# Attention scores of two heads on TensorE's two row halves, row maxima of several heads per VectorE operation

### Which function is being tuned?

```python
B, T, E = x.shape                       # 4, 1024, 128
k = layernorm((x @ Wk.T).reshape(B, T, 16, 8), kln_g, kln_b) * E ** -0.25
q = layernorm((x @ Wq.T).reshape(B, T, 16, 8), qln_g, qln_b) * E ** -0.25
v = (x @ Wv.T).reshape(B, T, 16, 8)
dot = einsum('bihd,bjhd->bhij', q, k)
att = softmax(where(causal, -inf, dot), axis=-1)
x = layernorm(x + einsum('bhij,bjhd->bihd', att, v).reshape(B, T, E) @ Wo.T + bo)
# ... router, top 8 of 160 experts, shared expert, second layernorm
```

### What does the change do?

`q6` loses its zeros: two heads of a pair share 128 partitions, and each matmul reads one half of the rows. `score_pair` issues two heads' tiles one after the other on the two halves, into two banks. `score_group` does so with the blocks: even heads go to one bank and odd heads to the other of a slot, with one pair of heads in it or, for blocks up to 256 columns, both; the causal mask is added by four half-row matmuls. `take` reduces a slot's 2 or 4 heads at once, 20 times a unit. There are two slots of two banks (`RING`), which the turned outputs and guards now share; a table made when the program is built gives each its slot and what it waits for.

```diff
-            q6 = [asb(f"q6_{g}", [P, GH, SEQ], BF16) for g in range(GROUPS)]
+            q6 = [asb(f"q6_{g}", [P, GH // 2, SEQ], BF16) for g in range(GROUPS)]
...
-                    pool.memset(q6[c - CPB][:, :, :], 0.0).then_inc(cleared, 1)
-                    pool.memset(k6[c - CPB][:, :, :], 0.0).then_inc(cleared, 1)
...
-        ps_top = [ps(f"ps_top{n}", [P, CH]) for n in range(BANKS)]
+        ps_top = [ps(f"ps_top{n}", [P, 2, CH]) for n in range(RING)]
         ps_s = [ps(f"ps_s{n}", [P, CH]) for n in range(BANKS)]
         ps_o = ps("ps_o", [P, CH])
-        ps_turn = ps("ps_turn", [P, CT, P])
...
-        blocks = [(h, i, j0) for h in range(GH) for i in range(KT) for j0 in range(0, (i + 1) * P, CH)]
+        groups = []
+        for i in range(KT):
+            for j0 in range(0, (i + 1) * P, CH):
+                w = min(CH, (i + 1) * P - j0)
+                groups += [(i, j0, w, pairs) for pairs in ([(0, 1)] if 2 * w <= CH else [(0,), (1,)])]
...
-                nc.vector.reduce_max(top[:, h, col:col + 1], ps_top[n % BANKS][:, 0:w], AX.X).then_inc(top_taken, 1)
+                to = top[:, :, col].rearrange("p (q e) -> p e q", e=2)[:, :, pairs[0]:pairs[0] + many]
+                nc.vector.reduce_max(to, ps_top[slot][:, :, 0:many * w].rearrange("p e (q w) -> p e q w", w=w), AX.X
+                                     ).then_inc(top_taken, 1)
...
-                done = nc.tensor.matmul(ps_top[n % BANKS][:, 0:w], q6[g][:, h, i * P:(i + 1) * P], k6[g][:, h // 2, j0:j0 + w],
-                                        start=True, stop=not diagonal)
-                if diagonal:
-                    done = nc.tensor.matmul(ps_top[n % BANKS][:, w - P:w], identb[:, :], maskq[:, :], start=False, stop=True)
+                for at, hp in enumerate(pairs):
+                    out = slice(at * w, (at + 1) * w)
+                    for e in range(2):
+                        half = slice(HALF * e, HALF * e + HROWS)
+                        done = nc.tensor.matmul(ps_top[slot][:, e, out], q6[g][half, hp, i * P:(i + 1) * P], k6[g][half, hp, j0:j0 + w],
+                                                start=True, stop=not diagonal)
+                    if diagonal:
+                        for n in range(2):
+                            for e in range(2):
+                                half = slice(HALF * e, HALF * (e + 1))
+                                done = nc.tensor.matmul(ps_top[slot][:, e, out.stop - P + HALF * n:out.stop], ident_of[n][half, :],
+                                                        mask_of[n][half, HALF * n:], start=False, stop=n == 1)
...
-            def score_tile(g, u, k):
+            def score_pair(g, u, k):
                 c, j, h = tiles[k]
                 n = columns(k)
-                pe.wait_ge(prob_ready, NE * u + k + 1)
-                nc.tensor.matmul(ps_s[k % BANKS][:, 0:n], k6[g][:, h // 2, j * P:(j + 1) * P],
-                                 q6[g][:, h, (c + 1) * CH - n:(c + 1) * CH], start=True, stop=True).then_inc(scores, 1)
+                pe.wait_ge(prob_ready, NE * u + k + 2)
+                for e in range(2):
+                    half = slice(HALF * e, HALF * e + HROWS)
+                    nc.tensor.matmul(ps_s[(k + e) % BANKS][:, 0:n], k6[g][half, h // 2, j * P:(j + 1) * P],
+                                     q6[g][half, h // 2, (c + 1) * CH - n:(c + 1) * CH], start=True, stop=True).then_inc(scores, 1)
...
+            def ring_free(b, need):
+                what, count = need
+                if what == "guard":
+                    pe.wait_ge(guard_kept, 2 * (attention_unit(b, count) + 2))
+                else:
+                    pe.wait_ge(top_taken, FIRST_TAKEN + TAKEN * b + count)
```

More of the change, by code:

```diff
@@ L40 @@
 BANKS = 3
+RING = 2
 EPS = 1e-5
@@ L440, in attend, with ring_turn, ring_guard @@
         identb = sb("identb", [P, P], BF16)
-        maskq = sb("maskq", [P, P], BF16)
-        ps_top = [ps(f"ps_top{n}", [P, CH]) for n in range(BANKS)]
+        ident_of = [sb(f"ident_half{n}", [P, P], BF16) for n in range(2)]
+        mask_of = [sb(f"mask_half{n}", [P, P], BF16) for n in range(2)]
+        ps_top = [ps(f"ps_top{n}", [P, 2, CH]) for n in range(RING)]
         ps_s = [ps(f"ps_s{n}", [P, CH]) for n in range(BANKS)]
         ps_o = ps("ps_o", [P, CH])
-        ps_turn = ps("ps_turn", [P, CT, P])
-        ps_guard = ps_turn[0:2 * GH, :, :].rearrange("p a e -> p (a e)").bitcast(BF16)
+        def ring_turn(slot):
+            return ps_top[slot][:, 0, :].rearrange("p (a e) -> p a e", e=P)
+        def ring_guard(slot):
+            return ps_top[slot][0:2 * GH, 0, :].bitcast(BF16)
         consts_ready = sem("consts_ready")
@@ L469, in attend @@
         xs_cleared = sem("xs_cleared")
-        FILLS = 2 + 1
+        FILLS = 1 + 12
         CLEAR = HALVES * STEPS * CT // UNITS
-        blocks = [(h, i, j0) for h in range(GH) for i in range(KT) for j0 in range(0, (i + 1) * P, CH)]
-        NB = len(blocks)
+        groups = []
[3 more added lines that the diff above has]
+                groups += [(i, j0, w, pairs) for pairs in ([(0, 1)] if 2 * w <= CH else [(0,), (1,)])]
+        NG = len(groups)
+        HALFG = NG // 2
         key_tiles = [[*range(CT * c, CT * (c + 1)), *range(CT * c)] for c in range(CPB)]
@@ L488, in columns @@
             return CH - P * max(0, j - CT * c)
[L492 to L495, removed]
+        pair_work = [columns(k) + P for k in range(0, NE, 2)]
+        order = [(1, n) for n in range(HALFG, NG)] + [(2, n) for n in range(HALFG)]
+        group_work = [P + len(groups[n][3]) * groups[n][2] for _, n in order]
@@ L496, in attend @@
+        beside = [[] for _ in range(NE // 2)]
         for at, item in enumerate(order):
-            share = sum(block_work[:at]) / sum(block_work)
-            beside[sum(sum(tile_work[:k + 1]) <= share * sum(tile_work) for k in range(NE))].append(item)
-        k_last = next(k for k in range(NE) if (1, NB - 1) in beside[k])
+            share = sum(group_work[:at]) / sum(group_work)
+            beside[sum(sum(pair_work[:k + 1]) <= share * sum(pair_work) for k in range(NE // 2))].append(item)
@@ L501, in attend, with turns_beside @@
+        k_last = 2 * next(k for k in range(NE // 2) if (1, NG - 1) in beside[k])
         K_KEEP, EARLY = C0 + GH + 2, 3
[L502 to L507, removed]
+        K_O1, K_O0, K_GUARD = 6, C0 + 12, max(k_last + 6, C0 + 16)
+        VALUES_AT = 4
+        def turns_beside(g, k, last):
+            found = [("group", ahead, n) for ahead, n in beside[k // 2] if not (last and g + ahead >= GROUPS)]
+            found += [("o", 1, 0)] if k == K_O1 else []
+            found += [("o", 0, 0)] if k == K_O0 else []
+            found += [("guard", 0, 0)] if k == K_GUARD and not (last and g == GROUPS - 1) else []
+            return found
@@ new lines, in attend, with ring_table @@
+        FIRST_TAKEN = NG + HALFG
+        FIRST_TURNS = NG + 1 + HALFG
+        def ring_table(last):
+            kinds, table, at = [("group", 0), ("group", 0)], {}, 0
+            for g in range(GROUPS):
+                for k in range(0, NE, 2):
+                    for n, (kind, _, _) in enumerate(turns_beside(g, k, last)):
+                        before = kinds[-2]
+                        slot = (FIRST_TURNS + len(kinds) - 2) % RING
+                        if before[0] == "guard":
+                            need = ("guard", before[1])
+                        else:
+                            need = ("taken", sum(one[0] != "guard" for one in kinds[2:-1]) if len(kinds) > 2 else -1)
+                        table[g, k, n] = slot, need
+                        kinds.append((kind, g))
+            table["end"] = (FIRST_TURNS + len(kinds) - 2) % RING, sum(one[0] != "guard" for one in kinds[2:])
+            return table
@@ L509, in place @@
+        ring = {last: ring_table(last) for last in (False, True)}
+        TAKEN = ring[False]["end"][1]
         def place(b, g, ahead):
@@ L523, in put_guard @@
                         n = part * GH + h
-                        sp.dma_start(q6[g][row:row + 1, h, :], guardT[n:n + 1, :]).then_inc(guard_loaded[g], 16)
+                        sp.dma_start(q6[g][row:row + 1, h // 2, :], guardT[n:n + 1, :]).then_inc(guard_loaded[g], 16)
             def batch(b, last):
@@ L593, in keep_o, with keep_guard, guard_slot @@
                 act.copy(oT[c][:, :], ps_o[:, :]).then_inc(o_kept, 1)
-            def keep_guard(u, half):
+            def keep_guard(u, half, slot):
                 act.wait_ge(guard_turned, u + 1)
                 at = slice(half * CH, (half + 1) * CH)
-                act.copy(guardT[:, at], ps_guard[:, at]).then_inc(guard_kept, 1)
+                act.copy(guardT[:, at], ring_guard(slot)[:, at]).then_inc(guard_kept, 1)
+            def guard_slot(g, last):
+                n = len(turns_beside(g, K_GUARD, last)) - 1
+                return ring[last][g, K_GUARD, n][0]
             def exponentials(u, k):
@@ L627, in _ @@
```

(123 more changed lines are left out.)

13 lines of the change are left out of this document (4 added, 9 removed).

### What does the profiler show before the change?

The page is one execution under the profiler, slowest core; times in us unless marked ns, Lnnn a source line. Parts: engine busy times, 40 slices in busy tenths (PEclk is TensorE's granted clock), DMA queues, the critical chain, the costliest instruction groups (busy, mean ns, idle before and its releaser), DMA issues. The chain is left out here.

```text
span 1489.6 us, 31527 instructions
## 1 busy us (share of the span) xinstructions
PE 1023.2 (69%) x7796; PEld 628.9 (42%) x7796; DVE 927.6 (62%) x2750; ACT 756.6 (51%) x1623; POOL 687.5 (46%) x748
## 2 busy tenths in 40 slices
PE   6517999799979999975644340799989988730000
PEld 3202444344434444324533240688878767620000
DVE  1759888588758888606669891344436666545444
ACT  4430777477757777763212020688878767630000
POOL 9100222122222222213237777777747777347775
PEclk9868999899989999995557575899999999975555
DMA  3583143333333343312159271799999988752221
GB/s 118 188 240 100 39 151 102 98 97 98 98 98 97 121 155 86 104 40 57 54 124 218 77 181 49 218 299 299 302 265 289 280 246 252 207 145 66 67 67 48
DMA packets 291824, 217.41 MB, mean 146 GB/s; under 512 B 63013, under 2 KB 264457, under 8 KB 291721
## 3 DMA queue, kind: packets, MB, share of 16 engines
q1 hardware_dynamic: 263432, 136.48, 33.3%
q0 software_dynamic: 28288, 79.73, 17.7%
HBM read 96.33 MB, written 119.54 MB: 145 GB/s over the span
## 5 line engine op out<-in xcount | busy, mean ns | idle before, releaser
L642 DVE TENSOR_REDUCE top<-ps_top 128x1 f32<-128x512 f32 (+3 forms) x768 | 378.4, 551 | 87.6 <-PE ps_top L711 66.1
L605 ACT ACTIVATE prob<-ps_s 128x512 f32<-128x512 f32 (+3 forms) x768 | 334.7, 494 | 165.7 <-PE ps_s L719 148.5
L708 PE MATMUL ps_top<-k,q 128*128 128x512 bf16 (+3 forms) x768 | 244.5, 339 | 40.7 <-POOL oT L551 27.8
L719 PE MATMUL ps_s<-q,k 128*128 128x512 bf16 (+3 forms) x768 | 241.1, 336 | 24.9 <-ACT prob L605 13.8
L1476 DVE TENSOR_SCALAR w_st<-w_all 128x192 f32 x640 | 139.0, 278 | 184.4 <-PE ps_d L1558 135.3
L576 POOL TENSOR_SCALAR_AFFINE_SELECT prob<-prob 128x512 f32<-128x512 f32 x128 | 81.6, 638 | 240.5 <-ACT prob L605 240.5
L1558 PE MATMUL ps_d<-w_st,hT 128*128 128x128 f32 x1280 | 189.8, 292 | 0.0
L1558 PEld LDWEIGHTS ps_d<-w_st,hT 128*128 128x128 f32 x1280 | 158.9, 195 | 28.4 <-issue 28.4
L734 PE MATMUL ps_o<-prob,v_now 128*32 128x512 f32 (+3 forms) x1536 | 163.4, 504 | 3.4 <-ACT oT L593 3.4
L1439 POOL DMA_INDIRECT first_rows<-expert_out,idx_out x128 | 128.7, 1005 | 53.6 <-issue 41.0
L1183 POOL DMA_INDIRECT expert_in<-x_tok,idx_in x128 | 126.9, 992 | 54.9 <-issue 41.5
(11 more groups left out here) (184 smaller groups left out, 1218.5 us busy)
## 6 DMA issues: line engine op xcount, KB each, us to landing
expert_in<-zeros POOLq DMA_DIRECT2D x16, 2560.0 KB, 13.8
xg<-expert_in SPq DMA_DIRECT2D x160, 256.0 KB
expert_out<-y SPq DMA_DIRECT2D x160, 256.0 KB
o_tok<-L_ffn_w_down SPq DMA_DIRECT2D x32, 320.0 KB
q<-q_split SPq DMA_DIRECT2D x32, 224.0 KB
k<-k_split SPq DMA_DIRECT2D x32, 224.0 KB
o_tok<-L_ffn_w_gate SPq DMA_DIRECT2D x16, 320.0 KB
expert_in<-x_tok,idx_in POOLq DMA_INDIRECT x256
```

The lines of the kernel that those rows point to most:

```text
L605: act.activation(prob[:, k % PROBS, 0:n], ps_s[k % BANKS][:, 0:n], ACT.Exp).then_inc(prob_ready, 1)
L642: nc.vector.reduce_max(top[:, h, col:col + 1], ps_top[n % BANKS][:, 0:w], AX.X).then_inc(top_taken, 1)
L708: done = nc.tensor.matmul(ps_top[n % BANKS][:, 0:w], q6[g][:, h, i * P:(i + 1) * P], k6[g][:, h // 2, j0:j0 + w], start=True, stop=not dia ...
L719: nc.tensor.matmul(ps_s[k % BANKS][:, 0:n], k6[g][:, h // 2, j * P:(j + 1) * P], q6[g][:, h, (c + 1) * CH - n:(c + 1) * CH], start=True, s ...
```

### What were the times without the change?

| what | value |
|---|---|
| median of 3 runs | 1483.3 us (1480.45 to 1493.09) |
| span of the profiled execution | 1489.6 us |
| TensorE busy over the span | 1023.2 us (69%) |
| VectorE busy | 927.6 us (62%) |
| ScalarE busy | 756.6 us (51%) |
| row maxima (`take`, L642) | 768 reductions, 378.4 us busy |
| exponentials (L605) | 768, 334.7 us busy |
| score blocks and their masks (L708, L711) | 768 and 512 matmuls |
| score tiles (L719) | 768 matmuls |
| first and last start of a score block | 112.3 and 620.8 us |

### What did the forecast say?

The attention loop was taken as bound by TensorE's in-order stream. Units at 27.4 instead of 30.4 us save 16 x 3.0 = 48 us, row maxima ahead 3 more: 51 us off, giving 1432 us, between 1402 and 1465.

### Faster or slower?

Slower: a run takes 4.4% more time than it did.

The changed kernel took 1550.28 us, the median of 4 runs (1542.15 to 1558.05), against 1485.07 us of the kernel before in the same session: a ratio of 1.0441, 95% interval 1.0409 to 1.0472. It is slower by about 65 us.

The account below looks back on a forecast made before the run.

Parts of the forecast that it names:

- The halves run side by side: Attention loop: both row halves run at once, halving two score streams of 7.7 us; about 7.5 us of TensorE work go.
- The loop is bound by TensorE's stream: Attention loop: TensorE's in-order stream, busy 98.0 of 100 us, sets the pace; a unit falls from 30.4 to 27.4 us.
- 12 steps: Attention unit: ScalarE idles about 0.5 us in each of 12 steps while TensorE finishes other work before the next score pair.
- 20 reductions for 48: Attention unit, VectorE: fewer reductions over the same columns save 2.5 to 4.3 us of 24.9 us.
- The row maxima ahead of the loop: Before the attention loop: one and a half units of row maxima at VectorE's pace give 3 us more.
- Nothing behind attention changes: After attention: the work stays the same and follows in series, so 51 us reach the end.
- The emptier TensorE loses its clock: Attention loop: TensorE's clock drops, or halves don't overlap; unit 31.5 us, kernel 1500 us; chance of slower 0.07.

### Why was the prediction wrong: freed TensorE time was not the loop's, and it cost the clock?

The prediction was 1432 us, between 1402 and 1465; measured were 1550.28 us against 1485.07. The direction was wrong. A unit, four heads of one sequence, was forecast to go from 30.4 to 27.4 us; it went from 31.0 to 37.6 in most of the loop.

The main cause of the slowdown is in two parts. Issuing the score work in pairs and groups made the loop longer, from 31.0 to 35.7 us a unit, measured at full clock with all matmuls over 128 rows as before. The row halves then gave back only part of it while the clock held (33.2 to 33.4 us, in two units at 0.95 clock), and most of the time it didn't hold: with TensorE idle more often, the granted clock went to 1.2 GHz for 17.1 of each 37.6 us, and the unit to 37.6 us. One unused 512-column matmul ahead of each pair brought the clock from 0.78 to 0.98 and the unit down to 35.1 us, with work added. The changed kernel has both kinds of unit in one run, with equal VectorE and ScalarE time: 33.4 us at clock 0.95, 37.5 us at 0.77, and the 4.2 us between them lie in the part that the one does at 0.90 and the other at 0.50.

As a sum of a unit: 31.0; tiles in twos +2.2, measured in the kernel before; groups, slots and the shifted turns +2.5 (a difference of two kernels); row halves -2.3 to -2.5; clock +4.2 to +4.4; 37.6 us. The split of the first two depends on the order: with each tile's own wait put back in the kernel with groups and full rows, the unit fell by only 1.2 us, to 34.5. From two unused matmuls a pair (37.5 us) and one (35.1 us), both at 0.98 clock, an estimate of 32.7 us for none follows, by which the halves give 3.0 and the clock takes 4.9. Either way the changed kernel is over 31.0 without the clock.

Point by point:

- "The halves run side by side, 7.5 us of TensorE work go." Right: behind a pair of 512-column matmuls the next one starts after 0.23 us on the halves and after 0.44 over all rows. TensorE's busy time in a unit fell by less, from 30.4 to 25.8 us at nearly full clock. The Trainium skill, "TensorE: Matmul & The Clock Gate", Part 3, has small matmuls in distinct row groups run at once, and the trace agrees.
- "The loop is bound by TensorE's stream, so what goes there comes through, less 0.5 us idle in each of 12 steps." This is the step that failed. TensorE's 98% busy before was record time, with latencies in it; in a unit of 31.0 us its loads of keys already waited 6.5 us for exponentials. The forecast put ScalarE at 22.2 us a unit and its idle time at 5.2 on top, where its own windows had 8.2 (30.4 less 22.2). Nothing showed that this would shrink, and the 12 steps alone make 6.0, so that even the terms as written give 28.2 us and not 27.4, which would be 13 us more for the kernel. ScalarE's busy time came out at 22.8 us, but its idle time grew from 8.4 to 10.6 us at nearly full clock and to 14.8 at the alternating one. The place was right, the 12 steps in which TensorE has values between two pairs, and the size was not: 0.7 us each at nearly full clock and 1.0 at the alternating one. A further 1.5 us or so are small waits at the other pairs, where a round trip of 1.16 us stood against 1.08 us of exponentials. The Trainium skill, "TensorEngine Tiling (Array Packing)", PSUM Bottleneck, states that tiling speeds up TensorE but not the evacuation of PSUM; the trace agrees, with ScalarE at 22.6 us a unit before and 22.8 after.
- "20 reductions for 48 save VectorE 2.5 to 4.3 us." Mis-sized: 25.4 to 23.9 us, so 1.5. And it was off the path: VectorE waits 8.8 us a unit for TensorE at nearly full clock, against 4.8 before.
- "The row maxima ahead of the loop give 3 us." Mis-sized: from the first reduction to the first exponential it took 35.8 us before and 33.7 after, so 2.1. Missed was that the attention stage starts earlier, with the first reduction at 102.4 instead of 112.7 us. Of these 10.3 us, 7.6 are what the missing zeros give: with them back it was 110.0. The first exponential came 12.4 us earlier in all.
- "Nothing behind attention changes." Right: what follows the last exponential's start differs by 1.3 us.
- "The emptier TensorE loses its clock, the unit grows to 31.5 us: 1500 us", with a chance of 0.07 together with halves that don't overlap. This was the right mechanism, given too small a chance and too small a size. It was weighed against a stretch behind attention with TensorE 61% busy at 0.54 of the clock. The unit at full clock was underestimated, so the clock's price was laid on 27.4 us instead of 33. The Trainium skill, "TensorE: Matmul & The Clock Gate", Part 1: "the default state is throttled, and activity releases the throttle". The runs agree: with 24 unused matmuls more in a unit the mean clock of the loop was 0.98 instead of 0.78. Without them the clock is 1.00 and 0.50 by turns, and no wait of TensorE in such a unit is longer than 1.7 us, so no long pause was needed to lose it here.

What stays open: which of the group's three parts (more matmuls in one piece between the pairs, two slots instead of three banks, the turns in the same slots) costs the 2.5 us. With groups and full rows TensorE waits for VectorE only 1.2 us a unit, and ScalarE's idle time grew most where values stand between two pairs (10.0 us against 7.0 before), which speaks for the first; it wasn't run apart. Nor do the runs show why two units in the middle kept the clock and the others lost it, nor what the 2.7 us are by which the attention stage starts earlier with the zeros still in place.

### What carries over to other kernels?

Before TensorE time is taken out of a loop, ask which round trip the loop turns on. If TensorE is marked busy but its loads wait for another engine, a cheaper matmul can become idle time, and here idle time cost the clock of the work that was left. A burst of two tiles through three buffers has one tile of slack where single tiles have two; count the slack in units of the consumer's work, against the measured round trip and against the longest piece of other work that stands between two bursts. A cheap probe is to add useless matmuls where TensorE waits: if the loop gets shorter, the clock was part of its length; if it gets longer, as with two matmuls a pair here, try fewer before judging.

### What did the runs show of the hardware?

- A loop can fall into step with the clock: 20.5 us at 2.4 GHz and 17.1 us at 1.2 GHz add up to the unit's own 37.6 us, again and again, though no single wait of TensorE in it exceeds 1.7 us.
- The same part of a unit, with 7.91 us of ScalarE's work in both, took 12.10 us at 0.90 of the clock and 16.28 us at 0.50.
- A reduction of 512 columns takes 686 ns; one over two banks with 1024 columns takes 1223 ns. Over the run the gain is smaller than these two suggest: all row maxima fell from 378.4 to 349.4 us, in 320 instructions instead of 768.
- A kernel with more matmuls in the loop had shorter units: 35.1 us with one filler in each pair, 37.6 us without.
